# A reordered step of the 16-head attention: PV in one lump, scores in pairs of tiles

### Which function is being tuned?

```python
# x: (16, 512, 128)
def global_attention(x, gamma, beta, Wq, Wk, Wv, Wo):     # 16 heads of 64, 512 tokens
    xn = layer_norm(x, gamma, beta)
    q, k, v = heads(xn @ Wq), heads(xn @ Wk), heads(xn @ Wv)
    att = einsum('bhid,bhjd->bhij', q, k) / 8
    att = att + alibi_bias(512, 16)                        # slope(head) * -|i - j|
    p = softmax(att, axis=-1)
    out = einsum('bhij,bhjd->bhid', p, v)
    return merge_heads(out) @ Wo

x = x + global_attention(layernorm(x), ...)
x = x + windowed_stack(layernorm(x), ...)   # 2 layers: 8 heads, window 64, xpos rotary, gated MLP
```

### What was edited?

It alters only the order of the pieces in the main loops of TensorE, ScalarE and VectorE; every piece is still issued as often as before, and no buffer is added.

```diff
--- before.py
+++ after.py
@@ -351,34 +351,34 @@
                     project_values(q + 1, pt_ps[:, q % 2, :])
 
             for K in range(0, 17):
-                turn(K - 1, 1, 0)
-                next_scores(K, 2)
-                next_scores(K, 3)
-                next_values(K - 1)
-                turn(K - 1, 1, 1)
+                turn(K - 1, 3, 1)
                 mix(K - 1, 0)
-                turn(K - 1, 2, 0)
-                turn(K - 1, 2, 1)
-                next_keys(K - 1)
                 if K - 1 == G - 1:
                     output_pair(6)
                 mix(K - 1, 1)
-                turn(K - 1, 3, 0)
-                turn(K - 1, 3, 1)
+                mix(K - 1, 2)
+                mix(K - 1, 3)
+                next_scores(K + 1, 0)
+                next_scores(K + 1, 1)
                 if K - 1 == 1:
                     pe.wait_ge(k_low, 4)
                     turn_tokens(1)
                 output_tokens(K - 1)
-                next_scores(K + 1, 0)
-                next_scores(K + 1, 1)
-                mix(K - 1, 2)
                 if K == G - 1:
                     for p in range(6):
                         output_pair(p)
                 turn(K, 0, 0)
+                turn(K, 0, 1)
                 next_queries(K)
-                turn(K, 0, 1)
-                mix(K - 1, 3)
+                turn(K, 1, 0)
+                turn(K, 1, 1)
+                next_scores(K + 1, 2)
+                next_scores(K + 1, 3)
+                next_values(K)
+                turn(K, 2, 0)
+                turn(K, 2, 1)
+                next_keys(K)
+                turn(K, 3, 0)
             output_pair(NPAIR - 1)
 
         @block.scalar
@@ -468,25 +468,25 @@
                 for h in range(2):
                     exponential(0, q, h)
 
-            for K in range(-1, 16):
-                next_exponential(K + 1, 2, 1)
-                copy_next_keys(K)
-                next_exponential(K + 1, 3, 0)
-                take_even(K, 3)
-                next_exponential(K + 1, 3, 1)
-                next_exponential(K + 2, 0, 0)
-                take_even(K + 1, 0)
-                if K + 1 == 2:
+            for K in range(1, 17):
+                next_exponential(K - 1, 3, 0)
+                next_exponential(K - 1, 3, 1)
+                split_weights(K - 1)
+                take_even(K - 1, 0)
+                next_exponential(K, 0, 0)
+                if K - 1 == 2:
                     affine_tokens(1)
-                copy_next_queries(K + 1)
-                next_exponential(K + 2, 0, 1)
-                take_even(K + 1, 1)
-                next_exponential(K + 2, 1, 0)
-                next_exponential(K + 2, 1, 1)
-                split_weights(K + 1)
-                next_values(K + 1)
-                next_exponential(K + 2, 2, 0)
-                take_even(K + 1, 2)
+                copy_next_queries(K - 1)
+                take_even(K - 1, 1)
+                next_exponential(K, 0, 1)
+                next_exponential(K, 1, 0)
+                next_exponential(K, 1, 1)
+                next_values(K - 1)
+                take_even(K - 1, 2)
+                next_exponential(K, 2, 0)
+                copy_next_keys(K - 1)
+                next_exponential(K, 2, 1)
+                take_even(K - 1, 3)
 
         @block.vector
         def _(dve):
@@ -606,31 +606,31 @@
                     lower_keys(1, m_ps[:])
             dve.wait_ge(rinv_zeroed, 1)
 
-            for K in range(0, 17):
+            for K in range(1, 33):
+                next_bias(K - 1, 3, 0)
+                lower_next_keys(K - 2)
+                take_odd(K - 2, 3)
+                stack_step(K - 2, 3)
+                next_bias(K - 1, 3, 1)
+                invert(K - 1)
+                next_bias(K, 0, 0)
+                next_bias(K, 0, 1)
+                add_tokens(K - 2)
+                take_odd(K - 1, 0)
+                stack_step(K - 1, 0)
+                if K - 1 == 0:
+                    normalise(1)
+                next_bias(K, 1, 0)
+                next_bias(K, 1, 1)
+                lower_next_queries(K - 1)
                 take_odd(K - 1, 1)
                 stack_step(K - 1, 1)
-                next_bias(K, 2, 1)
-                next_bias(K, 3, 0)
+                next_bias(K, 2, 0)
+                scale_mixed(K - 2)
                 take_odd(K - 1, 2)
                 stack_step(K - 1, 2)
-                next_bias(K, 3, 1)
-                lower_next_keys(K - 1)
                 split_weights(K - 1)
-                add_tokens(K - 1)
-                take_odd(K - 1, 3)
-                stack_step(K - 1, 3)
-                next_bias(K + 1, 0, 0)
-                next_bias(K + 1, 0, 1)
-                next_bias(K + 1, 1, 0)
-                next_bias(K + 1, 1, 1)
-                invert(K)
-                lower_next_queries(K)
-                take_odd(K, 0)
-                stack_step(K, 0)
-                if K == 0:
-                    normalise(1)
-                scale_mixed(K - 1)
-                next_bias(K + 1, 2, 0)
+                next_bias(K, 2, 1)
             for q in range(NT):
                 add_out(1, q, sc_ps[:, q, 0:D])
             dve.wait_ge(x_added, NB * NT)
```

### What does the profiler show before the change?

How to read it: one execution, slowest core, us unless ns; L and a number is a source line. 1 busy time by engine, 2 the same in 40 slices (tenths; PEclk the granted TensorE clock), 3 DMA queues, 4 the chain that set the end, 5 groups by cost and what they waited for, 6 DMA issues and landing times. The chain is left out here.

```text
span 475.1 us, 9776 instructions; the slowest of 8 cores (471.3 to 475.1 us)
## 1 busy us (share of the span) xinstructions
PE 420.0 (88%) x3160; PEld 270.1 (57%) x3160; DVE 358.0 (75%) x1224; ACT 315.8 (66%) x826; POOL 143.6 (30%) x133
## 2 busy tenths in 40 slices
PE   0999899999999999999998477859899999898766
PEld 0355454555555565565574255748677777777654
DVE  4487667667676676778845989888999999998741
ACT  1597677677777656767741356857988889897631
POOL 0000031000000000000000558776778787886300
PEclk9999999999999999999999568897999999999987
DMA  7202222111101101110010021020111202020010
GB/s 194 71 14 66 75 60 60 34 37 38 35 27 45 28 20 46 45 39 29 27 45 0 1 46 25 11 46 21 26 26 23 56 4 57 3 45 19 7 34 22
DMA packets 22018, 17.88 MB, mean 38 GB/s; under 512 B 11300, under 2 KB 16336, under 8 KB 21968
## 3 DMA queue, kind: packets, MB, share of 16 engines
q1 hardware_dynamic: 21968, 17.26, 14.0%
HBM read 11.94 MB, written 0.59 MB: 26 GB/s over the span
## 5 line engine op out<-in xcount | busy, mean ns | idle before, releaser
L422 ACT ACTIVATE prob<-biased,negmax 128x512 f32<-128x512 f32 x128 | 91.2, 714 | 19.6 <-DVE negmax L511 19.6
L259 PEld LDWEIGHTS pt_ps<-ident,prob 128*128 128x128 f32 x512 | 56.4, 141 | 64.7 <-issue 50.0
L511 DVE CUSTOM_DVE_ANT_0 biased<-sc_ps,dist 128x512 f32<-128x512 f32 x128 | 83.0, 686 | 7.9 <-PE sc_ps L243 6.3
L259 PE MATMUL pt_ps<-ident,prob 128*128 128x128 f32 x512 | 74.6, 280 | 0.0
L559 DVE COPY PT<-pt_ps 128x512 f32<-128x512 f32 x64 | 44.0, 688 | 34.5 <-PE pt_ps L259 32.6
L280 PE MATMUL o_ps<-PT,V 128*64 128x512 f32 x256 | 68.9, 617 | 0.0
L452 ACT ACTIVATE PT<-pt_ps 128x512 f32<-128x512 f32 x64 | 38.2, 598 | 45.4 <-PE pt_ps L259 45.4
L1261 ACT ACTIVATE w_prob<-w_biased,w_negmax 128x128 f32<-128x128 f32 x128 | 49.8, 395 | 15.2 <-DVE w_negmax L1371 15.2
L860 POOL MEMSET w_kT<- 128x512 f32 x1 | 0.5, 524 | 187.9 <-POOLq L174 187.9
L915 POOL TENSOR_TENSOR w_prob<-w_prob,w_rinv 128x512 f32<-128x512 f32 x32 | 36.3, 1133 | 40.9 <-DVE w_rinv L1380 40.9
L1371 DVE CUSTOM_DVE_ANT_0 w_biased<-w_s_ps,mask 128x128 f32<-128x128 f32 x128 | 29.3, 284 | 3.4 <-PE w_s_ps L1060 3.1
(11 more groups left out here) (164 smaller groups left out, 965.4 us busy)
## 6 DMA issues: line engine op xcount, KB each, us to landing
Rs<-r_rows SPq DMA_DIRECT2D x32, 128.0 KB, 2.9
w_V_even<-w_V SPq DMA_DIRECT2D x28, 128.0 KB, 2.3
thirds<-in_L_ffn_wqkv_dram SPq DMA_DIRECT2D x6, 256.0 KB, 3.7
r_rows<-rinvT SPq DMA_DIRECT2D x64, 1.0 KB
l_rope<-in_c_rope_dram SPq DMA_DIRECT2D x2, 512.0 KB, 4.2
l_w<-in_L_ffn_w_dram SPq DMA_DIRECT2D x2, 341.0 KB
X<-in_x_dram SPq DMA_DIRECT2D x2, 256.0 KB, 3.8
wqkv<-in_L_attn_Wq_dram SPq DMA_DIRECT2D x1, 512.0 KB, 5.8
```

The costliest lines, as they stand in the source:

```text
L259: ins = nc.tensor.transpose(pt_ps[:, h, q * P:(q + 1) * P], prob[:, g % 2, NT * h + q, k * P:(k + 1) * P], ident[:])
L422: nc.scalar.activation(prob[:, g % 2, i, :], biased[:, n % BIASED, :], ACT.Exp, bias=negmax[:, n:n + 1], scale=-1.0, accum_out=sums[:, g, ...
L511: nc.vector.tensor_tensor_reduce(out=biased[:, n % BIASED, :], in0=sc_ps[:, n % SC_BANKS, :], in1=dist[:, c:c + S], scale=slope(head), sca ...
```

### What were the times without the change?

| | value |
|---|---|
| median time | 478.77 us |
| the profiled execution's own time | 476.87 us |
| its span on the slowest core | 475.1 us (cores 471.3 to 475.1) |
| TensorE matmul busy | 420.0 us (88%), 3160 instructions |
| TensorE weight loads | 270.1 us (57%) |
| VectorE busy | 358.0 us (75%) |
| ScalarE busy | 315.8 us (66%) |
| granted TensorE clock, mean of the core | 0.953 |

### What was expected?

TensorE was taken to bound the global attention; 0.21 us from transposes, 0.10 from the key projection and 0.15 from PV pairs gave 0.46 us a step, 7.4 us over 16 steps, hence 471.3 us, range 466.5 to 476.0.

### Did it help?

The kernel now needs 1.1% less time.

The changed kernel takes 473.54 us (median of 4, 472.94 to 474.25) against 478.74 us of the kernel before on the same chip, a ratio of 0.989 (95% interval 0.9875 to 0.9912). That is 5.2 us faster; 471.3 was forecast, with a range of 466.5 to 476.0. In some executions some cores show a lower mean granted clock (0.90 to 0.92 in place of 0.95 to 0.96) and take a few per cent longer, and the ratios leave out those that are clearly longer by it.

A forecast was written before the change was run, and what follows sets the result against it.

The forecast's parts named there:

- TensorE bounds the loop: Global attention: TensorE is busy for all 14.08 us of a step, so only a shorter TensorE stream shrinks it.
- the value tile's copy: Copy out of the single bank before the key projection: claimed among the tightest places, within a few tenths of a us.
- the lowered queries: Needed before the value projection: claimed among the tightest places, within a few tenths of a us.
- The fourth turned tiles: Fourth turned tile must wait for the first PV pair, as only three fit in PT; needed three pairs later.
- the entry into PV: Transposes ahead of PV: entering PV costs them 0.07 us; three of four such entries go, 0.21 us a step.
- the key projection loses 0.10 us: Key projection, now ahead of transposes instead of PV: 0.86 us in place of 0.96, saving 0.10 us.
- a third was to go from each of three pairs: PV pairs that now follow another pair: a third of each 0.15 us surplus goes, 0.15 us, at most 0.45.
- its upper bound: Whole step: the saving was put at 0.46 us, at most 0.76.
- The gain was counted over 16 steps: Global attention: the step's saving applied to 16 steps, 7.4 us in all, at most 12.
- the term for a middle step: One step: transposes, key projection and PV pairs together save 0.46 us, at most 0.76.

### Why was the prediction right in its direction and mechanism, and where its sum was off?

The main cause is shown: TensorE's stream got shorter because products of one kind stand together, above all the four PV pairs, which take 3.58 us as neighbours and took 1.01 us each apart. TensorE is busy for the whole of a middle step before and after, and its step went from 14.08 to 13.32 us with the same products. With only the PV pairs taken apart again, and everything on the other engines left as changed, the step took 14.13 us and the kernel 0.55% more than before the change. With a single PV pair moved beside another in the former kernel, the step took 13.93 us and the kernel 0.5% less.

Point by point:

- That TensorE bounds the loop, so that only its stream matters, held. VectorE (9.9 us a step) and ScalarE (9.8 us) kept up with 13.32 us; the value tile's copy and the lowered queries, named as tight, held no middle step up. The fourth turned tiles, which wait for the first PV pair, were copied well before the last pair needed them.
- The forecast took four transposes ahead of a projection as half of eight, 0.46 us of 0.92, and so the entry into PV as 0.07 us, with three such entries going: 0.21 us. This came near in size (all transposes together went from 4.08 to 3.81 us, 0.27), but its step from eight to four was wrong. The kernel before has four transposes ahead of a projection, and they take 0.50 us from start to start (core 4):

```profile
114.58 0.66 PE L259 MATMUL pt_ps<-ident,prob 128*128 128x128 f32 x4
115.08 1.02 PE L216 MATMUL m_ps<-xnT,wqkv 128*128 128x512 f32 x2
```

So entering PV costs about 0.03 us, and starting a group of transposes costs something too. The change made four groups of them out of six. With the PV pairs apart but the four groups kept, the transposes took 3.93 us: about 0.15 of the 0.27 us came with the joined groups, a term that the forecast did not have, and 0.12 with PV.

- That the key projection loses 0.10 us when transposes follow it missed: it went from 0.96 to 0.93 us, and 0.07 us stayed. The 0.86 us was that of the query projection and does not hold for every projection ahead of transposes; the value projection, behind scores, took 0.97 there in either kernel.
- Of the 0.15 us by which a PV pair exceeds a full-width projection, a third was to go from each of three pairs: 0.15 us, at most 0.45. This is the term that was most mis-sized. It measured 0.46 us: four pairs take 3.58 us, two take 1.86, one takes 1.01. Each pair that joins another costs 0.86 us, just what a full-width projection costs, so all of the surplus goes and not a third. The step saved 0.76 us where 0.46 was forecast and 0.76 was its upper bound.
- The gain was counted over 16 steps, and that is the step of the sum that failed the other way. Only the stretch of twelve steps from the query projection of step 1 to that of step 13 gained, 8.2 us in all; the beginning lost 0.6 us and the end about 1.4, like work compared. At the beginning, with the scores of the next step right behind, a score tile waited for biased tiles queued behind VectorE's normalisation of the second sequence; with that moved, 0.97 us came back. At the end the steps have no projections, and with PV gone from between them the transposes run into each other's copies: waits of 0.25, 0.15 and 0.85 us in step 15 and of 0.25 us twice in step 14, where before a PV pair stood in each gap. Putting PV back there bought 0.4 us only, since each lone PV pair cost 1.01 us again and two waits for VectorE (0.91 and 0.47 us) came with it. The loop therefore gained 6.2 us, not 7.4 or 12.
- The kernel's time fell by 5.2 us and not 6.2. The mean of the eight cores' spans in the profiled executions fell by 6.3 us (473.75 to 467.49), the slowest core's by 3.2. The windowed stack, which isn't touched, takes 212.3 to 216.2 us on different cores before and 212.4 to 216.7 after, and the loop starts anywhere from 26.5 to 29.8 us; in the profiled execution after, the core with the latest start also had the longest stack. Why the slowest core lies further from the mean after the change (4.4 us over four runs) than before (about 3 us) isn't shown.

So the forecast of 471.3 us was 2.2 us too low: the term for a middle step was too small, the number of steps to which it applies too large, and the two mostly cancelled.

The numbers can be put as a rough count. Call a border each place where the stream enters, leaves or changes a half-width kind (PV, whose tiles have 64 columns, or scores, whose tiles have 64 rows). There were 11 in a step before and 5 after: 0.76 us for 6, 0.13 each. One PV pair joined to another: one fewer, 0.15 us. The lump cut by the scores: one more, 0.16 us. All PV pairs apart: five more, 0.81 us with 0.11 us of stretched scores in it, so 0.14 each. The count is not exact. The kernel with all PV pairs apart has 10 borders, one fewer than the kernel before, and yet its step took 0.05 us more (0.06 less without the stretched scores). Places between full-width kinds are not free either: the key projection, behind transposes that follow a projection, takes 0.93 us where the query projection, behind transposes that follow scores, takes 0.86, and joined transposes save some 0.08 us (four ahead of a projection 0.50 us, eight 0.92). What a projection between two groups of transposes costs by itself stays open, as putting one back there made a wait instead.

### What carries over to other kernels?

Where one TensorE is busy from end to end, its list can still be shortened by reordering: read the distance from start to start of each group and compare the same group between different neighbours, since the busy share can't show it. Group products that use half the array; here a place where such a kind began or ended cost about 0.15 us, the more surely shown for PV (0.15 and 0.16 us in the two orders that differ in one such place), and full-width kinds may stand between to cover the copies out of PSUM. Apply the gain of a steady step to steady steps only: look at the first and the last ones by themselves, since they have other work in the gaps.

### What did the runs show of the hardware?

The weight loads show where the cost of a border may sit. Changed kernel, all engines, core 7:

```profile
118.14 0.14 PEld L259 LDWEIGHTS pt_ps<-ident,prob 128*128 128x128 f32 x1 [0.24 <-issue]
...
118.56 1.04 PE L259 MATMUL pt_ps<-ident,prob 128*128 128x128 f32 x8
...
121.41 0.20 PEld L280 LDWEIGHTS o_ps<-PT,V 128*64 128x64 f32 x4 [0.17 <-issue]
121.41 3.65 PE L280 MATMUL o_ps<-PT,V 128*64 128x512 f32 x16
...
121.89 0.14 PEld L280 LDWEIGHTS o_ps<-PT,V 128*64 128x64 f32 x2 [0.28 <-issue]
...
122.32 0.14 PEld L280 LDWEIGHTS o_ps<-PT,V 128*64 128x64 f32 x2 [0.28 <-issue]
...
124.99 0.19 PEld L243 LDWEIGHTS sc_ps<-kh,qh 64*128 64x128 f32 x2 [0.81 <-issue]
124.99 0.50 PE L243 MATMUL sc_ps<-kh,qh 64*128 64x512 f32 x2
```

The first transpose behind a projection has its weights loaded 0.42 us ahead (118.14, starting 118.56). PV's first load begins only with its own group (121.41 both), and so does that of the scores behind it (124.99 both), after 0.81 us without a load. Inside the lump the loads come every 0.43 us, and so do the half pairs (the products of one head). The first half pair takes 0.48 us and the last 0.53, so 0.05 and 0.10 us are paid at the two ends of a group; that the late load is the reason is inferred from these rows and wasn't isolated. It could as well follow from something else, such as that products of the new shape start only when those of the old one are through; no run here tells the two apart.

The Trainium skill, "TensorE: Matmul & The Clock Gate", section on the mechanism of row and column tiling, says that TensorE pulls a weight load ahead of matmuls in flight when it goes to rows that do not conflict or to the background weight buffer. The transposes behind a projection (0.42 us ahead) agree; the loads behind PV, which began with their own group, show that in this kernel it did not happen at that border. The same page of the Trainium skill, section "Back-to-back issue gap", gives 512 / 2.4 + 2.5, about 216 ns, as the gap of an isolated warm matmul of 512 columns. By that, an estimate for two is 0.43 us; the 0.43 us steps of two matmul instructions inside the lump, at a granted clock of 1.00, agree.

A second thing not expected: moving one query projection by four transposes made the loop 10.7 us longer (225.4 to 236.1). With one PSUM bank for each head's turned tile, 0.86 us of projection in the right place had covered a 0.69 us copy; with it elsewhere, the next transposes waited 0.35 us in a middle step. A middle step became 0.56 us longer (13.32 to 13.88); from the query projection of step 1 to that of step 13 it took 178.8 us for 169.1, and the end 1.1 us more.
